# Attention on eight cores: one exponential over four PSUM banks for a turn's last two product steps

**Profile.** How to read it: one execution, slowest core, us unless ns; L and a number is a source line. 1 busy time by engine, 2 the same in 40 slices (tenths; PEclk the granted TensorE clock), 3 DMA queues, 4 the chain that set the end, 5 groups by cost and what they waited for, 6 DMA issues and landing times. The chain is left out here.

```text
span 1409.1 us, 49063 instructions; the slowest of 8 cores (1399.4 to 1409.1 us)
## 1 busy us (share of the span) xinstructions
PE 1347.9 (96%) x21041; PEld 804.2 (57%) x21041; DVE 1277.2 (91%) x1454; ACT 1306.1 (93%) x1037; POOL 1053.0 (75%) x549
## 2 busy tenths in 40 slices
PE   6897999999999999999999999999999999999997
PEld 2443565556655665566655665566556665556657
DVE  6877999899999999999999999999989999999993
ACT  5177999999999999999999999999999999999990
POOL 0035788778887887788878888788878887888992
PEclk9999999999999999999999999999999999999997
DMA  9887344334342443334433444344433444344780
GB/s 295 265 227 192 106 131 125 81 107 126 110 128 73 123 133 106 102 104 117 133 104 93 125 110 129 82 114 132 112 109 90 118 133 109 87 100 104 147 144 9
DMA packets 106867, 173.80 MB, mean 123 GB/s; under 512 B 34133, under 2 KB 80525, under 8 KB 105877
## 3 DMA queue, kind: packets, MB, share of 16 engines
q1 hardware_dynamic: 97429, 166.15, 42.3%
q0 software_dynamic: 9216, 4.44, 2.6%
HBM read 155.08 MB, written 15.47 MB: 121 GB/s over the span
## 5 line engine op out<-in xcount | busy, mean ns | idle before, releaser
L903 ACT ACTIVATE at_sum<-at_sum 128x2496 f32<-128x2496 f32 (+1 forms) x387 | 884.1, 2285 | 0.7 <-DVE at_sum L865 0.7
L799 PE MATMUL at_score<-heads_q,heads_k 128*32 128x416 bf16 (+1 forms) x13416 | 800.1, 341 | 23.4 <-ACT at_single L898 9.1
L799 PEld LDWEIGHTS at_score<-heads_q,heads_k 128*32 128x32 bf16 x13416 | 531.0, 142 | 430.0 <-issue 258.5
L822 PE MATMUL at_acc<-at_sum,heads_v 128*9 128x416 f32 (+1 forms) x4644 | 678.8, 511 | 11.0 <-ACT at_sum L903 10.9
L778 POOL TENSOR_TENSOR at_single<-at_single,all_adj 128x832 f32<-128x832 f32 (+1 forms) x260 | 506.7, 1968 | 134.6 <-ACT at_single L898 134.5
L865 DVE SCALAR_TENSOR_TENSOR at_sum<-all_adj,at_score 128x832 f32<-128x832 f32 (+1 forms) x585 | 558.7, 1007 | 40.1 <-PE at_score L799 33.2
L778 POOL TENSOR_TENSOR at_single<-at_single,at_adj 128x832 f32<-128x832 f32 x256 | 510.0, 2034 | 106.1 <-ACT at_single L898 106.0
L865 DVE SCALAR_TENSOR_TENSOR at_sum<-at_adj,at_score 128x832 f32<-128x832 f32 x576 | 554.9, 1017 | 35.7 <-PE at_score L799 28.6
L898 ACT ACTIVATE at_single<-at_score 128x832 f32<-128x832 f32 x516 | 432.8, 861 | 5.5 <-PE at_score L799 5.5
L822 PE MATMUL at_acc<-at_single,heads_v 128*9 128x416 f32 (+2 forms) x2580 | 408.1, 443 | 0.0
L822 PEld LDWEIGHTS at_acc<-at_sum,heads_v 128*9 128x9 f32 x4644 | 159.7, 90 | 75.9 <-ACT at_sum L903 52.4
(11 more groups left out here) (115 smaller groups left out, 249.0 us busy)
## 6 DMA issues: line engine op xcount, KB each, us to landing
heads_k<-k_parts_scratch SPq DMA_DIRECT2D x129, 468.0 KB
all_adj<-adj_t SPq DMA_DIRECT2D x52, 416.0 KB, 5.4
at_adj<-adj_t SPq DMA_DIRECT2D x52, 416.0 KB, 5.3
heads_v<-v_scratch SPq DMA_DIRECT2D x129, 117.0 KB
heads_q<-q_parts_scratch SPq DMA_DIRECT2D x128, 58.5 KB
attended_scratch<-at_o SPq DMA_DIRECT2D x448, 14.6 KB
all_joined_rows<-attended_scratch POOLq DMA_DIRECT2D x6, 576.0 KB, 7.7
pr_w<-w SPq DMA_DIRECT2D x6, 512.0 KB, 9.2
```

Of the source, the lines that this page charges most:

```text
L799: last = pe.matmul(score[n % SCORES][row:row + STRIP, parity, 0:w], keys[:, PAIR * plan.pair[step] + parity, row:row + STRIP], q[t % KQV][ ...
L822: last = pe.matmul(acc[t % 2][row:row + VW, a:a + w // cuts], v[t % KQV][:, PAIR * plan.pair[n % S] + parity, :], slot(n)[:, parity, a:a + ...
L903: act.activation(tile, tile, ACT.Exp).then_inc(exped, 1)
```

**Timings so far.**

| | us |
|---|---|
| median of 3 runs | 1419.24 (1416.13 to 1426.08) |
| profiled execution | 1410.89 |
| its span, slowest core | 1409.1 |
| other cores' spans | 1399.4 to 1407.9 |
| busy PE / DVE / ACT / POOL | 1347.9 / 1277.2 / 1306.1 / 1053.0 |

**Reference program.**

```python
# layer 1, h = relu(layernorm(x)), H = 8, d = 128
q = (h @ Wq.T).reshape(d, n, H)          # k and v likewise
a = jnp.einsum('dnh,dmh->dnm', q, k) * scale
a = a + adj + adj
a = jax.nn.softmax(a, axis=2)
out = jnp.einsum('dnm,dmh->dnh', a, v)
x = x + out.reshape(n, H * d) @ Wo.T
```

**Modification.** In a turn whose steps 11 and 12 lie in slots 0 and 1 or 1 and 2, the two form one unit with one activation over both slots (4 banks, 1664 columns). The turn in which they lie in slots 2 and 0 keeps two instructions; that is every third, so 86 of 129 turns are joined. The joined instruction waits until both steps are scored, and both slots are freed when it ends. The six tiles for single exponentials become one tensor, so that two neighbours can be written at once, and the three score slots become one PSUM tensor. The four adjacency exponentials for the next block, one in each of four turns, stand ahead of step 12's in ScalarE's order before, and ahead of the joined one after.

```diff
@@ class Steps
+        last_two = [m for m in by_kind[1] if m >= S - 2]
+        assert last_two == [S - 2, S - 1] and SINGLES % 2 == 0 and by_kind[1].index(S - 2) % 2 == 0
-        self.units = [[S * t + m for m in steps] for t in range(len(self.turns)) for steps in in_turn]
+        self.units = []
+        for t in range(len(self.turns)):
+            if (S * t + S - 2) % SCORES < SCORES - 1:
+                self.units += [[S * t + m for m in steps] for steps in in_turn if steps[0] not in last_two] + [[S * t + m for m in last_two]]
+            else:
+                self.units += [[S * t + m for m in steps] for steps in in_turn]
...
-                self.slot[n] = (kind, seen[kind] % (SINGLES if kind else SUM_SLOTS), place)
-            seen[kind] += 1
+                self.slot[n] = (kind, (seen[kind] + place) % SINGLES, 0) if kind else (kind, seen[kind] % SUM_SLOTS, place)
+            seen[kind] += len(steps) if kind else 1
@@ def attend
-        singles = [s.sb(f"single{i}", [P, 1, PAIR, NB]) for i in range(SINGLES)]
+        single = s.sb("single", [P, SINGLES, PAIR, NB])
+        singles = [single[:, i:i + 1] for i in range(SINGLES)]
...
-        score = [s.ps(f"score{i}", [P, PAIR, BANK]) for i in range(SCORES)]
+        all_scores = s.ps("score", [P, SCORES * PAIR, BANK])
+        score = [all_scores[:, PAIR * i:PAIR * (i + 1)] for i in range(SCORES)]
@@ block.scalar
-                if early >= 0 and early < plan.products and n % S == S - 1:
+                if early >= 0 and early < plan.products and steps[-1] % S == S - 1:
                     exp_adjacency(b + 1, early)
                 product, i, _ = plan.slot[n]
                 if product:
-                    act.wait_ge(scored, n + 1)
-                    if plan.tenant[n] is not None:
-                        act.wait_ge(used, plan.used(plan.tenant[n]))
-                    act.activation(slot(n), scores_of(n), ACT.Exp).then_inc(exped, 1)
+                    act.wait_ge(scored, steps[-1] + 1)
+                    tenants = [plan.tenant[m] for m in steps if plan.tenant[m] is not None]
+                    if tenants:
+                        act.wait_ge(used, max(plan.used(m) for m in tenants))
+                    if len(steps) == 1:
+                        act.activation(slot(n), scores_of(n), ACT.Exp).then_inc(exped, 1)
+                    else:
+                        tile = single[:, i:i + 2].rearrange("p s c n -> p (s c) n")[:, :, 0:w]
+                        act.activation(tile, all_scores[:, PAIR * (n % SCORES):PAIR * (n % SCORES + 2), 0:w], ACT.Exp).then_inc(exped, 1)
```

**Predicted.** ScalarE was taken to bound attention. To the 1419.24 us before, the prediction added 37 us (67 turns x 0.55 us) and 2 us for the rest: 1,458 us, with 1,430 to 1,485 us holding it 8 times in 10.

**Effect.** Change in run time: +2.2%.

The changed kernel takes 1452.18 us (median; before 1419.24 us). The ratio is 1.0221, with a 95% interval of 1.0179 to 1.0263: slower by 2.2%, some 31 to 33 us. In some executions the cores of one die show a lower granted clock and the kernel takes longer, as one of the three of the changed kernel did (1587.09 us); the ratios leave such executions out, and so does the median of the last experiment. The span of the changed kernel's profiled execution is 1448.6 us, against 1409.1 us; the cores lie between 1435.9 and 1448.6 us. The two profiled executions are 39.5 us apart, so the size of the loss is known only to some us.

What follows compares the result with a forecast made beforehand.

Steps and rivals of the forecast that it cites:

- What bounds the kernel: In attention ScalarE is the bound: it waits only 2.0 us ahead of 411 product exponentials in 1,000 us.
- A small direct gain: On ScalarE, each joined pair saves 0.02 to 0.08 us of fixed cost; 86 x 0.05 = 4 us.
- A late start of about 0.6 us: ScalarE's joined exponential starts about 0.6 us later, since step 12's scores need step 9's slot, which VectorE frees late.
- How the late start turns into lost time: Two held slots delay the next step 1's scores; VectorE stalls some 0.8 us; turns take 9.9 to 10.2 us against 9.55.
- The count of turns: Of 129 turns 86 join; in about 19 an adjacency exponential hides the wait, leaving 67 that lose time.
- the term of 0.55 us: Loss in each joined turn without an adjacency exponential ahead of the pair: 67 turns x 0.55 us, or 37 us.
- for the rest: An addition of 2 us beside the 37 us of the turns, its place in the kernel not given.
- The way to the other side: TensorE and VectorE draw ahead, step 12 is scored in time, only the 4 us count: 1,415 us; no separate chance given.

Runs made afterwards that it cites:

- the last experiment: The changed kernel, joined exponential kept, with TensorE's scores running 12 steps ahead of the values instead of 10: 1432.33 us, ratio 1.0166 to the kernel before.

**Why the prediction was right, and in which step it was not.**

The prediction was 1,458 us, 1,430 to 1,485 us; 1452.18 us was measured.

**What bounds the kernel: right.** ScalarE ran almost without a break before, with 2.0 us of waits ahead of 411 product exponentials in 1,000 us. In the kernel after it does the same work (busy 1310.3 us against 1306.1) but is idle for 32.3 us ahead of the joined instructions.

**A small direct gain: right.** 0.05 us a pair was estimated; start to start the joined instruction takes 1.46 us and two took 1.49. 86 x 0.03 us are under 3 us. Partly this was luck: the estimate set an exponential of 832 columns that reads PSUM (0.745 us) against one of 2496 that reads SBUF (2.19 us). With both from SBUF (0.79 and 2.19 us) the same sum gives a fixed part of 0.09 us. The Trainium skill, "ScalarE: Activation LUTs", section "What ACT_TABLE_LOAD costs", gives 186 ns + 0.833 ns an element for an activation with immediate scale and bias, and an overlap of about 93 ns back to back. By that, an estimate, each join would save 93 ns, 8 us in all. The trace of an exponential that reads SBUF agrees: 0.79 us for 832 elements a lane, 718.44 to 719.23, where the page's figures give 0.786. For those that read PSUM it does not: 0.745 us each before, and only 0.03 us saved by joining; the measurement decides.

**A late start of about 0.6 us: right in size.** The reason given was that step 12's scores go into the slot of step 9, which VectorE frees late. That is not quite what comes last: VectorE's addition of step 9 ends at about 776.8 us in the kernel before, and TensorE, busy with its queue, writes step 12 only from 777.32 on. That queue runs without a gap from step 9's scores on, at 775.21, and those wait for VectorE's addition of step 6. The timeline of the kernel before:

```profile
775.00 0.38 PEld L799 LDWEIGHTS at_score<-heads_q,heads_k 128*32 128x32 bf16 x8 [0.36 <-DVE at_sum L865]
...
776.62 0.89 PE L822 MATMUL at_acc<-at_sum,heads_v 128*9 128x416 f32 x8
```

In the kernel after ScalarE starts the pair 2.74 us after the sums' exponential before it (773.50 to 776.24), where 2.18 us is its own pace: 0.56 us late, 0.45 of it shown as idle.

**How the late start turns into lost time: the step that failed.** The prediction closed the loop through the held slots: the joined instruction keeps two of three score slots, the next turn's step 1 is scored late, VectorE stalls 0.8 us, and a turn takes 9.9 to 10.2 us (its terms add up to 9.85 to 10.05). That stall is in the trace, 0.60 us, and the size of the loop was well judged. But the kernel is as slow without the hold. With the hold alone (two exponentials, step 11's slot kept until step 12's is done, no late start) the kernel took 1414.46 us, 0.9996 of the kernel before. With the wait alone (two exponentials, step 11's waiting for step 12's scores, each slot freed by itself) it took 1448.23 us, 1.0241: all of the cost, with no stall at step 1.

**The main cause** is the wait for step 12's scores. Before, ScalarE could begin the pair with step 11, about 0.6 us earlier. In the changed kernel every joined turn without an adjacency exponential ahead of the pair runs at the period of a closed loop:

- the pair's start to that of the next exponential, 1.46 us, and the exponential of three sums, 2.28;
- the values call (TensorE's multiplication with the values) that waits for it, 0.14 us later, and stands ahead of step 5's scores, 0.69;
- step 5's scores until VectorE adds them, 0.59, and the additions of steps 5 and 6, until TensorE writes step 9's scores into the slot of step 6, 2.22;
- TensorE's queue from step 9's scores to step 12's, 2.10, and from there to the pair's start, 0.58.

That is 10.06 us, and 10.07 are measured (766.17 to 776.24), where ScalarE's own work is 9.55 us. With the wait alone the turn takes 10.13 us (769.14 to 779.27), as two instructions take 1.50 us. The held slots make a second loop in the changed kernel, 0.1 us shorter: with the values call taken out of the way (scores 12 steps ahead of the values instead of 10) the joined turn took 9.96 us. So the hold adds nothing to the first loop, and without it the turn is no shorter, although VectorE's stall of 0.60 us at step 1 is the larger one to be seen in the trace. With the pair split into two instructions and all waits kept the ratio was 1.0247, so the reading of four banks at once is innocent; with nothing joined and the new layout of tiles and slots it was 0.9988.

The loop can be shortened from TensorE's side: with the wait alone and the values calls two steps later (scores 12 steps ahead), they waited for no sums' exponential, and the ratio fell to 1.017. It did not fall to 1, as had been expected: then the slot of step 12, freed 0.55 us late, became the next route (9.91 us a turn). So the late start meets several routes of nearly equal length, and removing one leaves the next.

**The count of turns: right; the term of 0.55 us a touch large.** 86 turns are joined and in 19 of them an adjacency exponential hides the wait; there the turn went from 10.33 to 10.27 us, a small gain where the prediction allowed a loss. 67 x 0.52 us are 35 us, less 1 us in the 19 others: 34 us, against 31 to 33 by the medians and the ratio. The predicted sum was 39, 37 for the turns and 2 "for the rest", which no row gave. The two profiled executions (1410.89 and 1450.39 us) lie 39.5 us apart, so by how much the sum was too large is not settled.

**The way to the other side** (TensorE and VectorE draw ahead, 1,415 us) did not occur: each of the 50 joined instructions without an adjacency exponential in the stretch of 1,000 us waited.

**What to carry to other kernels.**

Two instructions on the engine that bounds a kernel are also two chances to start: joining them makes the first wait for the second's data, and where that data is made just in time, the wait is worth more than the fixed cost saved (here 0.56 us against 0.03). Before joining, read from the timeline when the last input is ready against when the first instruction starts now. Where other work stands ahead that covers the gap, joining gained 0.06 us a turn here; a kernel that joins only there was not run. A stall that is seen in a trace is not yet the cause: a kernel in which several engines are busy for 88% of the span or more has loops of nearly equal length, and only taking the parts of the change one by one told which one mattered.

**What was not expected of the hardware.**

The fixed part of an exponential that reads PSUM is small when such instructions follow each other: 0.745 us for 832 columns and 1.46 for 1664, from one start to the next, against 0.79 for 832 that come from SBUF. And one instruction that reads four banks runs beside TensorE's writes into the others at the pace of two that read two banks each (1.46 us against 1.50).
